# Second attention: where the first rounds compute the values of key tile 0, and their filler matmuls

### What does this kernel compute?

```python
x = x + attn_a(layernorm(x))          # 16 heads of 8
x = x + ffn(layernorm(x))             # 128 -> 512 -> 128, silu
x = x + attn_b(layernorm(x))          # the stage of this change: 16 heads of 64, causal
x = x + ffn(layernorm(x))

def attn_b(residual):
    q = einsum('bsd,hda->bhsa', residual, Wq) + bq     # k, v alike
    scores = einsum('bhsa,bhta->bhst', q, k) / 8
    pattern = softmax(where(causal, scores, -1e5), axis=-1)
    z = einsum('bhst,bhta->bhsa', pattern, v)
    return einsum('bsha,had->bsd', z, Wo) + bo
```

### What does the change do?

In rounds 0 to 2 the fillers, and the wait in front of them, are taken out, and the values of key tile 0 are computed in their place, ahead of the turned maxima and of the projections. From round 3 on the order stays as it was. Nothing else changes.

```diff
                 if i > 0:
                     denominators(i - 1)
                 if i > 2:
                     out_product(i - 3)
-                else:
-                    pe.wait_ge(F.v_copied, F.count(0, 1, 2 * TU))
-                    keep_busy((5, 3, 3)[i], bO)
+                if i < 3:
+                    pv_b(i, 0)
                 if nxt:
                     turn_max_b(i + 1)
                 if ahead:
                     project_b(i + 2, 0)
                     project_b(i + 2, 1)
-                pv_b(i, 0)
+                if not (i < 3):
+                    pv_b(i, 0)
                 if not nxt:
                     spread(i - 1)
                     denominators(i)
```

### Where does the old version spend its time?

How to read it: one execution, slowest core, us unless ns; L and a number is a source line. 1 busy time by engine, 2 the same in 40 slices (tenths; PEclk the granted TensorE clock), 3 DMA queues, 4 the chain that set the end, 5 groups by cost and what they waited for, 6 DMA issues and landing times.

```text
span 213.9 us, 4733 instructions; the slowest of 8 cores (213.0 to 213.9 us)
## 1 busy us (share of the span) xinstructions
PE 198.0 (93%) x1790; PEld 129.7 (61%) x1790; DVE 136.3 (64%) x297; ACT 124.1 (58%) x217; POOL 103.4 (48%) x149
## 2 busy tenths in 40 slices
PE   6879989999998999988989999999999999999994
PEld 6736543443453453537956757576858677667983
DVE  2698999967969565406538555566665756436751
ACT  2218969886875668691765655463746373381080
POOL 6345581997990004902520091828365563860270
PEclk9999999999999999999999999999999999999999
DMA  6889800000001000000000000344251626160001
GB/s 141 249 236 274 262 25 0 5 0 0 3 0 37 3 0 3 0 5 5 0 0 0 3 0 0 24 28 34 18 40 14 43 13 42 12 41 4 2 5 49
DMA packets 8934, 8.65 MB, mean 40 GB/s; under 512 B 1104, under 2 KB 7248, under 8 KB 8784
## 3 DMA queue, kind: packets, MB, share of 16 engines
q1 hardware_dynamic: 8912, 8.35, 22.7%
HBM read 6.31 MB, written 0.26 MB: 31 GB/s over the span
## 4 chain that ended last, share of the span: by engine, by line
PE 63%; DVE 14%; ACT 7%; POOL 5%; issue 5%; DMA 4%; SPq 1%; ACTq 0%; DVEq 0%; POOLq 0%
PE bank L1004 9%; PE bank L1016 7%; PE bank L809 6%; PE bank L747 5%; DVE a_neg_max L1474 4%; DMA x_all<-in_x_all 4%; PE bank L958 4%; PE bank L799 4%; PE bank L1044 3%; PE bank L888 3%; PE bank L932 2%; ACT a_probs L1251 2%; PE bank L933 2%; PE bank L980 2%; PE bank L935 2%
## 5 line engine op out<-in xcount | busy, mean ns | idle before, releaser
L1474 DVE TENSOR_REDUCE a_neg_max<-bank 128x1 f32<-128x512 f32 x64 | 40.6, 682 | 8.1 <-PE bank L747 8.0
L1251 ACT ACTIVATE a_probs<-bank 128x1024 f32<-128x1024 f32 x32 | 32.5, 1026 | 12.9 <-PE bank L799 12.7
L1318 ACT ACTIVATE a_probs<-bank 128x1024 f32<-128x1024 f32 (+1 forms) x24 | 22.9, 957 | 25.1 <-PE bank L1004 25.0
L606 POOL TENSOR_SCALAR_AFFINE_SELECT a_probs<-a_probs 128x256 f32<-128x256 f32 (+1 forms) x24 | 12.0, 515 | 39.8 <-ACT a_probs L1318 39.8
L1592 DVE TENSOR_REDUCE a_neg_max<-bank 128x2 f32<-128x768 f32 (+1 forms) x16 | 17.5, 1091 | 11.1 <-PE bank L970 11.1
L577 POOL TENSOR_TENSOR f_rstd<-f_var,minus_half 128x2 f32<-128x2 f32 x8 | 5.5, 705 | 36.7 <-DVE f_var L1518 36.7
L1016 PE MATMUL bank<-a_probs,x_all 128*64 128x512 f32 (+3 forms) x128 | 19.2, 440 | 0.0
L809 PE MATMUL bank<-a_probs,a_v_stack 128*32 128x512 f32 x128 | 17.9, 604 | 0.8 <-ACT a_probs L1251 0.8
L622 POOL TENSOR_TENSOR a_probs<-a_probs 128x512 f32<-128x512 f32 (+1 forms) x14 | 15.4, 1100 | 1.6
L1016 PEld LDWEIGHTS bank<-a_probs,x_all 128*64 128x64 f32 x128 | 8.4, 136 | 10.7 <-issue 9.3
L1004 PE MATMUL bank<-b_k,b_k 64*128 64x256 f32 (+2 forms) x88 | 13.9, 319 | 0.0
(11 more groups left out here) (207 smaller groups left out, 496.7 us busy)
## 6 DMA issues: line engine op xcount, KB each, us to landing
x_all<-in_x_all SPq DMA_DIRECT2D x3, 512.0 KB, 10.5
a_probs<-b_recip_den SPq DMA_DIRECT2D x48, 32.0 KB, 3.4
b_raw<-in_wqk_b SPq DMA_DIRECT2D x1, 1024.0 KB, 14.7
wide_consts<-in_wide SPq DMA_DIRECT2D x1, 704.0 KB, 12.4
x_all<-in_x_all SPq DMA_DIRECT2D x2, 256.0 KB, 3.2
fc_q<-in_fc_q SPq DMA_DIRECT2D x2, 256.0 KB, 12.9
b_raw<-in_wv_b SPq DMA_DIRECT2D x1, 512.0 KB, 12.0
b_wo<-in_wo SPq DMA_DIRECT2D x1, 512.0 KB, 11.4
```

Of the source, the lines that this page charges most:

```text
L606: last = nc.gpsimd.affine_select(out=to, in_=to, compare_op=ALU.is_ge, fill=0.0, base=0, pattern=[[0, 4 // len(blocks)], [1, P]], channel_ ...
L1251: nc.scalar.activation(PR[kt][:, a:a + HALF + 1:HALF, :], score_slot(n), ACT.Exp, scale=SCALE_A).then_inc(exp_done, 1)
L1318: nc.scalar.activation(to, src, ACT.Exp, scale=SCALE_B).then_inc(b_exp, 1)
L1474: nc.vector.tensor_reduce(NMW[g % 2][:, qt, 32 * p:32 * p + 1], pM[n % 3][:], AX.X, ALU.max, negate=True)\
```

### What were the times without the change?

| | before |
|---|---|
| time, median of 2 runs | 215.77 us (215.44 to 216.11) |
| time of the profiled execution | 215.94 us |
| its span, slowest core / all cores | 213.9 us / 213.0 to 213.9 us |
| granted TensorE clock, all cores | 1.000 of full speed |
| PE busy | 198.0 us (93%) |
| DVE / ACT / POOL busy | 136.3 / 124.1 / 103.4 us |
| PE share of the chain that ended last | 63% (DVE 14%, ACT 7%, POOL 5%) |

### What did the forecast say?

PE was taken to bound the kernel, except while waiting for VectorE's last maxima each round. About 0.5 us of 0.9 would remain in each of three rounds, 1.5 us in all: 214.2 us, between 213.2 and 215.3 us.

### Did it help?

The kernel needs nearly the same time, 0.48% less.

The changed kernel takes 214.72 us (median of 39 runs) where the kernel before takes 215.82 us (median of 38): the ratio is 0.9952, 95% interval 0.9937 to 0.9966, so about 1.1 us less. It is faster, clear of the noise, and far inside 2%. A few executions took longer, those of the changed kernel up to 228.14 us, on cores with a lower granted clock (0.87 in one of them); they are in the medians, but not in the ratio.

The account below looks back on a forecast made before the run.

Parts of the forecast that it names:

- The gain is real work in a hole that PE had to wait through: Ahead of the turned maxima, rounds 0 to 2: fillers and idle time (0.53 us in round 0) can take real work without cost.
- What leaves the end of the round is 0.9 us: At the round's end: key tile 0, 40% of 2.37 us, goes; the other tiles end near 127.9, not 128.74.
- A part of this goes to a wait for the second low half: Next round's first scores: low half ready about 128.05, start near 128.2; about 0.5 us of the 0.9 remain.
- later rounds only start earlier: Later rounds: they start earlier and nothing else changes, as nothing in them hangs on a fixed time; no size given.
- The turned maxima start 0.1 to 0.2 us later, partly made up as PE no longer restarts: Round 0, behind the moved products (about 123.6 to 124.5): maxima turned 0.1 to 0.2 us later, partly made up without a restart.
- The way to a slower kernel, a falling clock without the fillers: Second attention: PE's granted clock falls for some microseconds and late turns delay every round; about 219 us, 2% chance.

### Why was the prediction nearly right, and which term was too small?

The forecast was that the values of key tile 0, put ahead of the turned maxima (L980: PE transposes the row maxima that DVE delivers late), fill a hole and leave the end of the round shorter by 0.9 us, of which 0.5 us remain.

**The gain is real work in a hole that PE had to wait through: right.** With the fillers alone taken out, PE idled for 1.32 and 0.74 us instead, and the three rounds took 29.44 us against 29.47 us before. With the values moved into the hole they took 28.43 us. This is the main cause of the 1.1 us (ratio 0.9952): the values of key tile 0 run while PE would wait for DVE, and no longer lengthen the end of rounds 0 to 2.

The readings below are of round 1. These are PE's rows for it in the kernel before, and the last row is from its last round:

```profile
133.35 0.62 PE L753 MATMUL bank<-a_select 128*128 128x256 f32 x3
134.16 0.66 PE L980 MATMUL bank<-first_consts,a_neg_max 128*128 128x128 f32 x4 [0.19 <-DVE a_neg_max L1592]
134.57 0.48 PE L932 MATMUL bank<-b_xt_hi,b_wqk_hi 128*128 128x512 f32 x1
...
136.15 2.37 PE L1016 MATMUL bank<-a_probs,x_all 128*64 128x512 f32 x16
138.46 0.50 PE L958 MATMUL bank<-b_k,b_q 64*128 64x256 f32 x4
...
191.23 1.08 PE L1016 MATMUL bank<-a_probs,x_all 128*64 128x512 f32 x4
```

**What leaves the end of the round is 0.9 us: right.** From the first product of the values (L1016) to the next round's first scores (L958) it took 2.31 us before (136.15 to 138.46). The remaining three key tiles take 1.46 us (134.53 to 135.99), read in the changed kernel with part of DVE's work left out, so that no wait follows them. That is 0.85 us less.

**A part of this goes to a wait for the second low half: right, and of the right size.** The second low half (L1579) is what DVE computes of the next keys, and the next round's first scores need it. The forecast let the values end near 127.9 us and those scores start near 128.2 us, 0.3 us for the wait with the release and the restart. With the keys' low half cut to 256 columns the wait vanished and the rounds lost another 0.24 to 0.28 us each, 0.79 us in all. The same cut in the kernel before changed nothing that can be told from the spread of its cores (29.40 to 29.47 us for the three rounds, 29.39 to 29.47 us without it). The sentence that later rounds only start earlier held too: round 3 takes 9.90 us in both kernels.

**The turned maxima start 0.1 to 0.2 us later, partly made up as PE no longer restarts: this is the term that was mis-sized.** It measured 0.22, 0.26 and 0.25 us, read at the first projection from the start of the round (6.25, 6.15 and 6.14 us after, 6.03, 5.89 and 5.89 us before), and nothing of it was made up. The forecast had sized the product as 40% of all the values, 0.9 us, and reckoned with 0.1 us of delay further on. In round 1 the hole runs from 133.35 (the start of the fillers) to 134.16 us (the turned maxima), 0.81 us. The product standing alone takes 1.01 us from its start to that of the turned maxima (132.37 to 133.38). It overhangs the hole by 0.2 us, and it starts 0.05 us later in the round than the fillers did. In round 0 the hole is 1.39 us long, but the mask leaves only its last 0.78 us: the values start 4.83 us into the round, just where the forecast had put them, and the turned maxima had stood at 5.61 us. So there too it is the length of the product that the forecast had too small, by 0.1 us. The turned maxima then still take 0.42 us to the first projection (133.38 to 133.80), no less than after a wait for DVE (134.16 to 134.57 before). The timeline of the kernel before held such a product standing alone, in the last round (191.23 above), and PE's next instruction started 1.01 us behind it there too.

That such a delay counts in full was seen when the fillers were put back ahead of the moved values: the rounds grew by 0.20, 0.49 and 0.51 us and lost the whole gain. The sum by measured terms is 0.85 us less the 0.26 us later maxima less the 0.27 us wait: 0.32 us for round 1, where 0.33 us was measured. The terms are differences of the same timelines, so that they close is bookkeeping; what the experiments add is the cause of each. The forecast's terms were 0.9, 0.1 and 0.3 us. The forecast had 0.5 us a round and 214.2 us; 0.37, 0.33 and 0.34 us a round came, and 214.72 us. The 0.16 us that the late maxima cost beyond their term is nearly all that is missing in round 1.

**The way to a slower kernel, a falling clock without the fillers, did not come.** With the fillers alone taken out and PE idle for up to 1.32 us, the granted clock was 1.00 around both holes. In the profiled execution of the changed kernel the lowest mean of a core is 0.997, and that core's clock was 1.00 up to 208 us and 0.86 in the last four, behind the second attention. The 219 us given for this way were worked out from no row.

The Trainium skill, "Perfetto Trace Analysis", section "Optimization Strategies", advises to keep the matmul engine fed by optimizing the engines that block the critical path. The traces agree: the same cut of DVE's work was worth 0.79 us in the kernel where the chain went through it, and in the one where it did not, no more than the 0.08 us by which cores differ.

### What carries over to other kernels?

Work moved into a hole is worth its length at the old place, less what it overhangs the hole at the new one, less the wait that it had hidden at the old one. Size all three ahead: the hole against the length of the piece standing alone (not its share of a longer run), and the chain on the other engines that ran beside the piece while it stood at the old place. Fillers show where the hole is, but their length is not its size: take the time from the end of the real work ahead, or from the arrival of what the moved piece itself waits for (here the mask in round 0), to the release.

### What did the runs show of the hardware that was not expected?

A weight load does not always run ahead of its matmul. Weight loads (PEld) behind the output product in round 3, kernel after, and then behind the moved values in round 1:

```profile
151.22 0.97 PEld L1044 LDWEIGHTS bank<-b_wo,a_probs 128*128 128x128 f32 x8 [0.20 <-issue]
152.10 0.47 PEld L980 LDWEIGHTS bank<-first_consts,a_neg_max 128*128 128x128 f32 x4
```

```profile
133.38 0.42 PEld L980 LDWEIGHTS bank<-first_consts,a_neg_max 128*128 128x128 f32 x4 [0.81 <-DVE a_neg_max L1592]
```

Behind the output product the load of the turned maxima starts 0.11 us ahead of its matmul (152.10 and 152.21), soon after DVE had them ready (151.98). Behind the moved values both start at 133.38, although DVE had the maxima ready at 133.09 (131.86 + 1.23). With the fillers put back they were ready even 0.80 us before that load (133.21 and 134.01), and it still did not go ahead, so the maxima's lateness is not the reason. The Trainium skill, "TensorE: Matmul & The Clock Gate", section "Step-by-step: what each phase is for", says that PE pulls a weight load ahead of matmuls in flight when the row groups do not conflict or the load goes to the background buffer. The trace shows such a pull in the first place and none in the second. Whether one of these conditions failed there, or something else held the load, no run here shows.
